# Which DMA queue carries the rows of the maxima, and when the keys are stacked, in the first attention

**Profile.** How to read it: one execution, slowest core, us unless ns; L and a number is a source line. 1 busy time by engine, 2 the same in 40 slices (tenths; PEclk the granted TensorE clock), 3 DMA queues, 4 the chain that set the end, 5 groups by cost and what they waited for, 6 DMA issues and landing times. The chain is left out here.

```text
span 1778.4 us, 31264 instructions
## 1 busy us (share of the span) xinstructions
PE 1468.7 (83%) x11739; PEld 991.9 (56%) x11798; DVE 1277.7 (72%) x2552; ACT 1116.3 (63%) x1938; POOL 614.4 (35%) x559
## 2 busy tenths in 40 slices
PE   3799999999999999999993788888568898747686
PEld 2566665656666666665651555555446676523275
DVE  3476766566757757765656999998543799989875
ACT  1466655565656656665664777777444565579996
POOL 1053443344434434443453222321100454563100
PEclk9699888698979979987996999999888999969999
DMA  6545645374563735644511000000042131028399
GB/s 145 80 68 90 85 84 68 44 108 63 90 85 44 109 59 70 85 71 57 80 37 36 1 1 1 1 1 1 23 143 81 50 102 45 19 104 334 134 386 371
DMA packets 103154, 153.61 MB, mean 86 GB/s; under 512 B 10935, under 2 KB 83767, under 8 KB 96835
## 3 DMA queue, kind: packets, MB, share of 16 engines
q1 hardware_dynamic: 102716, 151.62, 39.0%
q10 hardware_dynamic: 288, 0.00, 0.0%
HBM read 65.80 MB, written 33.95 MB: 56 GB/s over the span
## 5 line engine op out<-in xcount | busy, mean ns | idle before, releaser
L625 DVE TENSOR_REDUCE neg_max<-psum 128x8 f32<-128x1024 f32 x256 | 313.2, 1223 | 167.6 <-PE psum L413 164.5
L544 ACT ACTIVATE exp_t<-psum 128x512 f32<-128x512 f32 x512 | 278.1, 596 | 115.4 <-PE psum L425 115.0
L708 POOL TENSOR_TENSOR sq<-u 128x256 f32<-128x256 f32 x64 | 39.2, 612 | 474.8 <-DVE u L642 474.8
L425 PEld LDWEIGHTS psum<-q_stack,k_stack 50*128 50x128 f32 x2048 | 150.5, 208 | 91.7 <-issue 76.4
L413 PE MATMUL psum<-k_stack,q_stack 48*128 48x256 f32 x1024 | 144.7, 364 | 54.2 <-issue 37.7
L425 PE MATMUL psum<-q_stack,k_stack 50*128 50x128 f32 x2048 | 188.5, 308 | 0.8 <-ACT exp_t L544 0.8
L716 POOL TENSOR_TENSOR rs<-rs,minus_half 128x16 f32<-128x16 f32 x64 | 186.9, 2921 | 5.0
L436 PE MATMUL psum<-exp_t,v_pad 128*32 128x256 f32 x2048 | 185.6, 438 | 0.0
L549 ACT ACTIVATE o_t<-psum 128x512 f32<-128x512 f32 x128 | 76.4, 597 | 134.7 <-PE psum L436 134.4
L413 PEld LDWEIGHTS psum<-k_stack,q_stack 48*128 48x128 f32 x1024 | 88.0, 210 | 114.6 <-issue 105.9
L533 ACT ACTIVATE q_stack<-psum 128x512 fp32r<-128x512 f32 x128 | 75.5, 590 | 83.7 <-PE psum L401 83.7
(11 more groups left out here) (209 smaller groups left out, 3317.8 us busy)
## 6 DMA issues: line engine op xcount, KB each, us to landing
k_stack<-k_hi SPq DMA_DIRECT2D x128, 256.0 KB, 8.7
g_scratch<-f_gelu SPq DMA_DIRECT2D x24, 1024.0 KB, 3.9
f_gelu<-g_scratch SPq DMA_DIRECT2D x24, 1024.0 KB, 14.8
k_stack<-k_lo SPq DMA_DIRECT2D x64, 256.0 KB, 9.0
x_state<-in_x SPq DMA_DIRECT2D x8, 1024.0 KB, 11.9
ctx_t<-in_ctx_t SPq DMA_DIRECT2D x64, 128.0 KB, 2.3
a_ctx_g<-in_ctx_t SPq DMA_DIRECT2D x32, 256.0 KB, 3.3
a_kt<-in_ctx_t SPq DMA_DIRECT2D x64, 128.0 KB, 2.3
```

What stands on the lines that cost most here:

```text
L425: r = e.matmul(psum[:, 2 + j, o:o + P], self.k_st[rows, b // 2 % self.NK, pair % 4, b % 2, pair // 4, i, :], self.q_st[rows, b % self.NQ, ...
L544: e.activation(self.prob[:, n % 3, j].rearrange("p n w t -> p (n w t)"), psum[:, 2 + j, :], ACT.Exp).then_inc(s["exp"], 1)
L625: e.tensor_reduce(self.negm[:, b % 2, :, :, 2 * u:2 * u + 2].rearrange("p j w n -> p j n w"), psum[:, 0:2, :].rearrange("p j (n w k) -> p ...
```

**Starting point.**

| what | value |
|---|---|
| time, median of two runs | 1787.17 us (1778.61 and 1795.72) |
| time of the profiled execution, its span | 1780.57 us, 1778.4 us |
| mean granted TensorE clock over the span | 0.893 |
| busy over the span | TensorE 83%, VectorE 72%, ScalarE 63%, GpSimd 35% |
| TensorE ahead of a `maxima` matmul, idle for no engine shown ("issue") | 37.7 us in 23 waits, the longest 2.3 us |
| TensorE ahead of a `maxima` matmul, idle for a stacking DMA | 11.6 us in 3 waits |
| a stacking DMA, median from issue to landing | 8.7 to 9.0 us |

**Task.**

```python
q1 = jnp.einsum('bshd,hed->bshe', qh, wq1)
k1 = jnp.einsum('bshd,hed->bshe', kh, wk1)
q2 = jnp.einsum('bshd,hed->bshe', qh, wq2)
k2 = jnp.einsum('bshd,hed->bshe', kh, wk2)
vp = jnp.einsum('bshd,hed->bshe', vh, wv)
s1 = jnp.einsum('bshe,bthe->bhst', q1, k1) / scale
s2 = jnp.einsum('bshe,bthe->bhst', q2, k2) / scale
attn = jax.nn.softmax(s1, axis=-1) - gain * jax.nn.softmax(s2, axis=-1)
o = jnp.einsum('bhst,bthe->bshe', attn, vp)
...
x = x + jnp.tanh(g_xattn[0]) * _L0_xattn_ref(_layernorm(x, axis=-1), ctx_1024, ctx_1024, ...)
x = x + jnp.tanh(g_ffn[0]) * _L0_ffn_ref(_layernorm(x, axis=-1), ...)
x = x + jnp.tanh(g_xattn[1]) * _L1_xattn_ref(_layernorm(x, axis=-1), ctx_1024, ctx_1024, ...)
x = x + jnp.tanh(g_ffn[1]) * _L1_ffn_ref(_layernorm(x, axis=-1), ...)
```

**Change tried.** The two DMAs of a sequence's rows of maxima leave SP's queue and are issued from ScalarE's, right after ScalarE's copy of the first half of the next sequence's queries. The stacking of pair p stands at tick 16p-14 in place of 16p-10 of SP's program, which puts it ahead of the load of the next pair's context.

```diff
@@ sp
-        def max_rows(b):
-            w.wait_ge(s["m_sb"], b + 1)
-            w.wait_ge(s["s_pe"], 4 * b + 4)
-            for j in range(2):
-                row = SLOT * j + MROW
-                e.dma_start(self.q_st[row:row + 2, b % self.NQ, :, :].bitcast(F32),
-                            self.m_row[16 * j:16 * j + 16, b % 2, :]).then_inc(self.s_mdma[b % 2], 16)
-
@@ sp
-            if (tick + 10) % 16 == 0 and 0 <= (tick + 10) // 16 < NSEQ // 2:
-                stack_keys((tick + 10) // 16, 0)
-                stack_keys((tick + 10) // 16, 1)
-            if u == 3 and 1 <= b <= NSEQ:
-                max_rows(b - 1)
+            if (tick + 14) % 16 == 0 and 0 <= (tick + 14) // 16 < NSEQ // 2:
+                stack_keys((tick + 14) // 16, 0)
+                stack_keys((tick + 14) // 16, 1)
@@ act
+        def spread_rows(b):
+
+            w.wait_ge(s["m_sb"], b + 1)
+            w.wait_ge(s["s_pe"], 4 * b + 4)
+            for j in range(2):
+                row = SLOT * j + MROW
+                e.dma_start(self.q_st[row:row + 2, b % self.NQ, :, :].bitcast(F32),
+                            self.m_row[16 * j:16 * j + 16, b % 2, :]).then_inc(self.s_mdma[b % 2], 16)
+
@@ act
                     max_rows(b - 1)
                 if 0 <= b + 1 < NSEQ:
                     q_stack(b + 1, 0)
+                if 0 <= b - 1 < NSEQ:
+                    spread_rows(b - 1)
```

**Predicted.** TensorE was taken to set the first attention's pace, slowed by idle stretches and low clock. A 128 us gain, less 32 for ScalarE's issues and some 10 remaining, left about 86 on 1780 to 1787: 1698 us, 8 in 10 between 1645 and 1765.

**Effect.** Run time went up by 2.3%.

The changed kernel took 1832.5 us (median), the kernel before 1792.6 us in the same comparisons; the ratio is 1.0227, with a 95% interval of 1.0185 to 1.027. It is slower by 2.3%; whether by more than 2%, the interval leaves open. Times in this document are medians over all runs, while ratios compare undisturbed runs alone (those within 1.5% of the fastest of their kernel) with such runs of the kernel before on the same chip, whose median there was between 1792.6 and 1820.7 us, so that kernels are compared by their ratios. The profiled execution took 1812.5 us, with a span of 1810.4 us and a mean granted clock of 0.905; the one of before had 1778.4 us and 0.893.

The account below looks back on a forecast made before the run.

Parts of the forecast that it names:

- The waits for the keys: First attention, TensorE ahead of a pair's first maxima: idle until stacking DMAs land; six DMAs about 7 us sooner end this.
- undisturbed pair: First attention, from one first half of the low keys to the next: 23.1 us, against 27.1 us on average.
- the 128 forecast: First attention: gain in us if all idle stretches and clock drops behind them vanish, (27.1 - 23.1) x 32.
- the 42 us taken off the 128: First attention: 32 us charged for ScalarE's issues and some 10 us for remaining idle stretches and slow clock.
- clearing the stacking's way: SP's queue: context's load and rows of maxima leave the stacking's way, so six DMAs go out about 7 us sooner.
- ScalarE's issues: ScalarE's fullest tick: two new issues a sequence, 81 us in all, mostly hidden; charged 0.5 us a sequence, 32 us.
- the other side: Second scores: maxima's DMAs meet the stacking, land late, stop TensorE; about 1815 us; slower by over 2% had chance 0.10.

**Why the prediction was wrong.**

The forecast was 1698 us, a gain from stacking the keys earlier, by way of TensorE's waits for them and of the low clock behind those waits. The change made the kernel slower by 2.3%.

**The main cause.** Moved ahead to where its data is ready, 7 us sooner in the pair that the prediction read, the stacking (six DMAs, 1.5 MB a pair) keeps the DMA engines full, at a share of 1.0 to 1.1, just when the rows of maxima of one of a pair's two sequences are sent. These rows, 16 KB, land 10.5 us after their issue, where TensorE wants them after 8.6 us; it stops ahead of the second scores, 53.5 us in 29 waits, and the lower clock follows, as it had followed the waits for the keys. Before the change too one sequence's rows in each pair met the stacking, but it was the other one: they landed after 9.3 us, were wanted after 10.6 us, and cost no wait. With the early stacking kept, but held until those rows had landed, and the context loaded a pair earlier, these waits fell to 6.9 us and the kernel took 1684.9 us, 0.939 of the time before; with the context loaded earlier and the rows left to meet the stacking, it took 1819.2 us, 1.007. The late rows are therefore worth 6.8%, more than the 6.1% by which the kernel without them was faster than before the change. The context's load, put behind the stacking, costs perhaps 1.6% more (1.0227 against 1.0069, two separate comparisons): 14.5 us of waits, 13.3 of them in the first 100 us, where the first sequence's result came 8.6 us later (100.84 against 92.22). With the second pair's context loaded ahead of the loop, which took 9 us of these waits away, the time could not be told from the changed kernel's.

**The waits for the keys cost what was forecast: right.** They vanished (49.3 us before, none in the changed kernel), and where nothing took their place a pair took 23.8 us, against the 23.1 us read from an undisturbed pair and 27.1 us on average before. The whole stage then gained 867.6 - 761.2 = 106 us of the 128 forecast, and the clock from 100 to 800 us rose from 0.87 to 0.98. The forecast time, 1698 us, is within 1% of what that kernel took, in part by luck: the 42 us taken off the 128 stand against 22 us that the stage really fell short and 12 us that the stages behind it took longer than before (882.6 against 870.5 us), for which there is no cause on record.

**The step that failed: that clearing the stacking's way costs nothing but ScalarE's issues.** The sum charged the rows with their issue time and put a late landing at nothing, without a reason. The collision stood in the text as the other side, at about 1815 us, which is within 2% of the time before or just at that bound, and the chances of "within 2%" and "slower" together were 0.23. Its mechanism was the right one, as the 53.5 us of waits show. Its size, a loss of about 32 us where the medians differ by 40, was right by luck: it was made of ScalarE's 0.5 us a sequence, which did not appear, and of stalls that stay as they were.

It could have been read from the trace before. There the rows of one sequence went out at 510.55 us, with the DMA engines almost idle (share 0.02 in that window), and the stacking kept them at a share of about 1 from 520 to 533 us (in this window the clock was 0.50 and the share 1.09):

```profile
522.00:525.00 3.00, 3.00 (x13) 1.72 (x16) 0.80 (x2) 1.57 (x4) 2.92 (x2) 0.50 1.09 139
```

Moved to where its data was ready, at 508 us, this block of 13 us covers the rows' issue. What a meeting costs stood there as well: the rows of the other sequence, issued at 496.09 us behind the stacking, were used at 506.73 us, 10.6 us later, while in the changed kernel TensorE wants the rows that meet it after 8.5 us (523.93 to 532.45 us). With the stacking moved ahead and the rows on SP's queue behind it, the kernel took 1988 us, with 183.4 us of waits for the rows. The queue of their own saves the rows a late issue behind six others, and with it most of the wait; it hardly shortens the way from issue to landing, 10.7 us on SP's queue and 10.5 us on ScalarE's.

**ScalarE's issues: oversized.** 32 us were charged. With the rows on ScalarE's queue and the stacking where it was, the ratio was 0.9929 (0.9825 to 1.0033): nothing that can be measured. In the kernel with rows and context out of the stacking's way, all that a pair lost against the undisturbed one was 0.7 us, 22 us in all, and TensorE waited 2.7 us for exponentials. In the changed kernel these waits came 29 times, as often as the stalls for the rows, 13.3 us in all, and they go where the late rows go, although ScalarE's issues stay.

**A repair that was not enough.** Letting only the rows go first took their waits to none and still ran at 1989 us: the context, behind the stacking on the same queue, then held TensorE for 177.5 us, 5.5 us in each of 32 pairs. The stacking keeps the DMA engines busy for some 13 of a pair's 27 us (520 to 533 us before the change), so a transfer that stands behind or beside it and is wanted before it is through stops TensorE next.

The Trainium skill, page "DMA: Bandwidth & Descriptors", section "Issuing engines are not separate DMA queues", says that DMAs of the scalar, sync and gpsimd engines run on the same 16 DMA engines and interleave, whichever engine started them. The trace agrees: on ScalarE's queue the rows that met SP's stacking moved their 32 packets in 3.7 us, and 0.9 us where they met nothing.

Between 100 and 800 us TensorE was idle for 32.9 us before the change, for 56.1 us in the changed kernel and for 11.5 us in the kernel with rows and context out of the way; its mean clock was 0.87, 0.90 and 0.98. Against the kernel before, the change thus lost by idle time, and its clock was a little higher; what it failed to gain went to both.

What stays open: why the slow stretches of the clock behind stalls of about 2 us were of different lengths in the two kernels, which is why the size of the loss, 2.3%, cannot be summed from the waits alone; and why 8.7 of the 32.0 us between the two profiled spans lie behind the last maxima.

**What to carry to other kernels.**

Before a large transfer is moved forward, list every small transfer whose issue falls into its new stretch, and how long after its issue each is wanted: a meeting costs nothing while the small transfer still lands in time. The DMA share of the windows shows where the engines are free. A second issuing queue takes a small transfer out of the line, but not off the engines; give it a start ahead of the large one (a wait on its landing) or a buffer more, so that it can go a period earlier. And where a stall vanishes and the time does not fall, read the list of waits again: the same stall is often there under another name.

**What the runs showed of the hardware.**

A small DMA beside a large one of another queue lost time twice. In the changed kernel's packet records the rows that met the stacking had their first packet about 3.7 us later after the issue than those that met nothing (5.0 against 1.3 us), and their last one 6.5 us later (6.4 to 6.7 us in 28 of 30 sequences); their semaphores were complete after 10.5 us in place of 2.6. The same page of the Trainium skill says under "Queues, rings and completion order" that a DMA engine goes round between its queues packet by packet; the stretched 3.7 us fit that, and the late first packet is not explained by it, and no run here separates what it is.

An idle stretch of about 2 us in a busy TensorE was followed by the lower of its two clock levels, 0.50 or 1.2 GHz, for stretches from a few us (537 to 543 us in the changed kernel) to 24 us (510 to 534 us in the kernel before). So a wait costs more than its own length. From the changed kernel to the one with rows and context out of the stacking's way, TensorE's waits for rows, context, keys and exponentials fell from 81.3 to 16.8 us, by 64.5 us, and the stretch from the first maxima to the last from 885.2 to 761.2 us, by 124 us; the mean clock from 100 to 800 us rose from 0.90 to 0.98 with it.
